# Moving ScalarE copies, projections and a weight search to other places in an attention and experts kernel

**Trace summary.** How to read it: one execution, slowest core, us unless ns; L and a number is a source line. 1 busy time by engine, 2 the same in 40 slices (tenths; PEclk the granted TensorE clock), 3 DMA queues, 4 the chain that set the end, 5 groups by cost and what they waited for, 6 DMA issues and landing times.

```text
span 1729.7 us, 45005 instructions
## 1 busy us (share of the span) xinstructions
PE 1514.9 (88%) x16388; PEld 1089.9 (63%) x16389; DVE 1314.3 (76%) x2967; ACT 1027.5 (59%) x2342; POOL 989.7 (57%) x1597
## 2 busy tenths in 40 slices
PE   8777989889889999998899999988999999889990
PEld 2355666666656776666567766665677666666660
DVE  2587888888778778877887788778877888555556
ACT  1365656656656666666666666666666666556660
POOL 3156764435487676556876765568766443553440
PEclk9999999999999999999999999999999999999995
DMA  6236842221363333212634332126233311347418
GB/s 181 55 89 150 151 75 43 60 55 22 68 117 66 70 63 63 55 22 63 123 66 70 62 64 55 21 62 124 63 67 55 59 32 26 89 137 228 133 41 297
DMA packets 329877, 144.41 MB, mean 83 GB/s; under 512 B 277346, under 2 KB 320389, under 8 KB 329672
## 3 DMA queue, kind: packets, MB, share of 16 engines
q1 hardware_dynamic: 304592, 105.41, 30.5%
q10 hardware_dynamic: 18168, 19.41, 3.7%
q0 software_dynamic: 6912, 16.83, 3.1%
HBM read 47.04 MB, written 29.53 MB: 44 GB/s over the span
## 4 chain that ended last, share of the span: by engine, by line
PE 48%; DVE 26%; ACT 8%; issue 5%; DMA 5%; SPq 2%; POOL 1%; ACTq 0%; DVEq 0%; POOLq 0%
PE of_ps L681 20%; PE s_ps L681 16%; PE t_ps L842 10%; DVE pT L1613 7%; DVE smax L1584 3%; ACT pT L1028 3%; DVE smax L1588 2%; DVE nmax L1595 2%; DMA qT<-work 2%; DVE smax L1566 1%; ACT probs L1155 1%; DVE work L1418 1%; DVE nmax L1592 1%; ACT probs L1160 1%; ACT work L1028 1%
## 5 line engine op out<-in xcount | busy, mean ns | idle before, releaser
L1613 DVE TENSOR_TENSOR pT<-t_ps,pT 128x512 f16<-128x512 f32 (+3 forms) x688 | 409.5, 598 | 164.0 <-ACT pT L1028 160.6
L681 PE MATMUL s_ps<-kT,qT 128*128 128x512 f16 (+3 forms) x2304 | 492.3, 328 | 12.4 <-DMA qT<-work 7.7
L1028 ACT CAST pT<-t_ps 128x512 f16<-128x512 f32 (+3 forms) x688 | 354.5, 515 | 235.1 <-PE t_ps L842 234.5
L842 PE MATMUL t_ps<-id,probs 128*128 128x128 f32 x2304 | 381.3, 280 | 74.7 <-DVE pT L1613 34.7
L842 PEld LDWEIGHTS t_ps<-id,probs 128*128 128x128 f32 x2304 | 256.9, 141 | 178.5 <-issue 90.6
L1155 ACT ACTIVATE probs<-s_ps,nmax,fac 128x640 f32<-128x640 f32 (+3 forms) x256 | 269.0, 1051 | 1.7 <-DVE nmax L1592 1.7
L681 PEld LDWEIGHTS s_ps<-kT,qT 128*128 128x128 f16 x2304 | 219.0, 99 | 80.4 <-DMA qT<-work 8.3
L681 PEld LDWEIGHTS of_ps<-ckv,pT 128*128 128x128 f16 x6912 | 241.1, 98 | 38.8 <-DVE o_sb L1447 8.8
L681 PE MATMUL of_ps<-ckv,pT 128*128 128x64 f16 x6912 | 258.3, 193 | 6.5 <-DVE o_sb L1447 6.1
L681 PE MATMUL of_ps<-weights,xT 128*128 128x512 f16 (+1 forms) x936 | 200.2, 351 | 37.0 <-DVE ks_sb L1405 19.0
L1584 DVE TENSOR_REDUCE smax<-s_ps 128x1 f32<-128x512 f32 (+1 forms) x256 | 157.2, 647 | 3.6 <-PE s_ps L681 3.2
(11 more groups left out here) (224 smaller groups left out, 2444.7 us busy)
## 6 DMA issues: line engine op xcount, KB each, us to landing
wgu_sb<-wgu ACTq DMA_DIRECT2D x8, 704.0 KB, 4.4
work<-lists SPq DMA_DIRECT2D x40, 128.5 KB
qT<-lists SPq DMA_DIRECT2D x40, 128.5 KB, 2.1
x_sb<-x SPq DMA_DIRECT2D x32, 128.0 KB, 2.4
x<-x SPq DMA_DIRECT2D x32, 128.0 KB, 2.5
dense<-den SPq DMA_DIRECT2D x32, 128.0 KB, 2.1
weights<-dense ACTq DMA_DIRECT2D x1, 4096.0 KB, 20.0
qT<-y_exp SPq DMA_DIRECT2D x16, 256.0 KB, 6.8
```

Of the source, the lines that this page charges most:

```text
L681: return pe_.matmul(o, a, b, start=start, stop=stop)
L842: last = pe_.transpose(t_ps[:, h, c * P:(c + 1) * P], probs[:, u % 2, g * L + j * P:g * L + (j + 1) * P], id32[:, :])
L1028: return act.copy(o, i)
L1613: dve.tensor_tensor(pT[:, u % 2, 1, h, 0:w], t_ps[:, h, 0:w], pT[:, u % 2, 0, h, 0:w], ALU.subtract).then_inc(s.lo_p, 1)
```

**Timings so far.**

| what | value |
|---|---|
| time before, median of 3 (lowest to highest) | 1742.45 us (1738.38 to 1745.92) |
| profiled execution, time / span | 1731.52 us / 1729.7 us |
| PE busy | 1514.9 us (88%) |
| DVE busy | 1314.3 us (76%) |
| ACT busy | 1027.5 us (59%) |
| POOL busy | 989.7 us (57%) |
| chain that ended last | PE 48%, DVE 26%, ACT 8%, issue 5%, DMA 5% |
| mean granted TensorE clock | 0.98 of full speed |

**Computes.**

```python
# x: (4, 1024, 256); H=16 heads, latent queries, E=16 experts, top 2
x = x + attn(layernorm(x))      # q = (h @ Wqa) @ Wqb; c_kv, k_pe = h @ Wkva; rope on q_pe and k_pe
                                # causal softmax(q k^T) v, then @ Wo
x = x + ffn(layernorm(x))       # top-2 routing over 16 experts of width 176, softmax weights
                                # plus a shared SwiGLU expert of width 352
```

**Change tried.**

- In the places of the tiles with 16 units (LONG) and with 4 units (THIRD), the projections `pe0`, `pe1`, `q0`, `q1` of tile t+2 are moved: in LONG to one each in units 1 to 4, in THIRD to (1,1), (1,3), (2,1), (2,3). They had begun at (0,3), right behind the latent projection at (0,2).
- ScalarE's copy of the first half of the output (`half_hi`) moves from place 0 to place 2 of its unit in LONG and MIDDLE, that of the other half (`out_hi(p, 1)`, now `other_hi`) from (1,0) to (1,2) in THIRD, MIDDLE and LONG. Place 0 is ahead of the exponential of the next unit, place 2 behind its first half, which in tiles with one head to a unit is all of it.
- ScalarE's copy of the gated rows (`hidden_hi`, now `up_hi`) moves in MIDDLE from (4,2) to (4,3).
- The search for the largest magnitude of the expert weights is cut into 38 pieces of 512 elements (it was 8 of 1408 and 8 of 1024), one each in listed units of tiles 4, 5, 11, 12 and 13 (it was in tiles 4, 5 and 6). The scales and GpSimd's reduction come in tile 14 and 13 instead of 7 and 6, and GpSimd splits the experts in tiles 14, 15, 20 to 23 and 28 to 30.

```diff
-LONG = {"lat": (0, 2), "pe0": (0, 3), "pe1": (1, 2), "q0": (2, 2), "q1": (3, 2), "gate": (5, 2), "up": (6, 2), "out": (7, 2),
-        "half": (8, 3), "half_hi": (9, 0), "down": (10, 2)}
-MIDDLE = {"lat": (0, 1), "pe0": (0, 2), "pe1": (0, 3), "q0": (1, 2), "q1": (2, 2), "gate": (3, 2), "up": (4, 2), "half": (4, 3),
-          "half_hi": (5, 0), "out": (5, 2), "down": (7, 2)}
-THIRD = {**MIDDLE, "lat": (0, 2), "pe0": (0, 3), "pe1": (1, 1), "q0": (2, 0), "q1": (2, 2)}
+LONG = {"lat": (0, 2), "pe0": (1, 2), "pe1": (2, 2), "q0": (3, 2), "q1": (4, 2), "gate": (5, 2), "up": (6, 2), "up_hi": (6, 2),
+        "out": (7, 2), "half": (8, 3), "half_hi": (9, 2), "other_hi": (1, 2), "down": (10, 2)}
+MIDDLE = {"lat": (0, 1), "pe0": (0, 2), "pe1": (0, 3), "q0": (1, 2), "q1": (2, 2), "gate": (3, 2), "up": (4, 2), "up_hi": (4, 3), "half": (4, 3),
+          "half_hi": (5, 2), "other_hi": (1, 2), "out": (5, 2), "down": (7, 2)}
+THIRD = {**MIDDLE, "lat": (0, 2), "pe0": (1, 1), "pe1": (1, 3), "q0": (2, 1), "q1": (2, 3)}
...
         E4 = 4
-        PIECES = [(ga[:, n * E4 * 2 * I_E:(n + 1) * E4 * 2 * I_E], P) for n in range(KD * E // E4)]
-        PIECES += [(gb[0:KE, n * E4 * D:(n + 1) * E4 * D], KE) for n in range(2 * E // E4)]
+        PIECE = 512
+        GU_PIECES, D_PIECES = KD * E * 2 * I_E // PIECE, 2 * E * D // PIECE
+        PIECES = [(ga[:, n * PIECE:(n + 1) * PIECE], P) for n in range(GU_PIECES)]
+        PIECES += [(gb[0:KE, n * PIECE:(n + 1) * PIECE], KE) for n in range(D_PIECES)]
...
-                if due("up", q, t, k, sub):
+                if due("up_hi", q, t, k, sub):
                     hidden_hi(q)
...
-                if has(p) and (k, sub) == (1, 0):
+                if has(t) and due("other_hi", p, t, k, sub):
                     out_hi(p, 1)
...
-            SEARCH = {4: {1: (0, 1), 4: (1, 2), 7: (2, 3), 10: (3, 4), 13: (4, 5)},
-                      5: {1: (5, 6), 4: (6, 7), 7: (7, 8), 10: (8, 9), 13: (9, 10)},
-                      6: {1: (10, 11), 3: (11, 12), 5: (12, 13), 7: (13, 14), 9: (14, 15), 11: (15, 16)}}
+            SEARCH_AT = [(4, k) for k in (0, 4, 5, 8, 9, 11, 13, 15)] + [(5, k) for k in (0, 4, 5, 8, 9, 11, 13, 15)]
+            SEARCH_AT += [(11, k) for k in (0, 3, 5, 6)] + [(12, k) for k in (0, 4, 5, 8, 9, 11, 12, 13, 15)]
+            SEARCH_AT += [(13, k) for k in (0, 4, 5, 8, 9, 11, 12, 13, 15)]
...
-                    if (t, k) == (7, 2):
+                    if (t, k) == (14, 2):
                         expert_scales()
...
+            EXPERTS_IN = {14: [0], 15: [1, 2], 20: [3], 21: [4, 5], 22: [6, 7], 23: [8, 9], 28: [10], 29: [11, 12], 30: [13, 14, 15]}
+
             def experts_in(t):
-                b, i = divmod(t, TB)
-                if b == 0:
-                    return [0] if i == TB - 1 else []
-                if i < TB // 2:
-                    return []
-                e = 1 + 5 * (b - 1) + i - TB // 2
-                return [e, e + 1] if i == TB - 1 else [e]
+                return EXPERTS_IN.get(t, [])
...
-                if t == 6:
+                if t == 13:
```

More of the change, by code:

```diff
@@ L83, in shifted @@
     return UNITS[i] == 2 and u == 0
-LONG = {"lat": (0, 2), "pe0": (0, 3), "pe1": (1, 2), "q0": (2, 2), "q1": (3, 2), "gate": (5, 2), "up": (6, 2), "out": (7, 2),
-        "half": (8, 3), "half_hi": (9, 0), "down": (10, 2)}
-MIDDLE = {"lat": (0, 1), "pe0": (0, 2), "pe1": (0, 3), "q0": (1, 2), "q1": (2, 2), "gate": (3, 2), "up": (4, 2), "half": (4, 3),
-          "half_hi": (5, 0), "out": (5, 2), "down": (7, 2)}
-THIRD = {**MIDDLE, "lat": (0, 2), "pe0": (0, 3), "pe1": (1, 1), "q0": (2, 0), "q1": (2, 2)}
+LONG = {"lat": (0, 2), "pe0": (1, 2), "pe1": (2, 2), "q0": (3, 2), "q1": (4, 2), "gate": (5, 2), "up": (6, 2), "up_hi": (6, 2),
[3 more added lines that the diff above has]
+THIRD = {**MIDDLE, "lat": (0, 2), "pe0": (1, 1), "pe1": (1, 3), "q0": (2, 1), "q1": (2, 3)}
 SECOND = {"lat": (0, 3), "pe0": (1, 1), "half_lo": (1, 1), "pe1": (1, 3), "gate": (2, 0), "up": (2, 1), "out": (2, 2), "q0": (2, 3), "q1": (3, 1),
-          "rope_sum": (3, 0), "half": (3, 0), "half_hi": (3, 1), "rope_hi": (3, 2), "rope_lo": (3, 3), "down": (4, 0)}
+          "rope_sum": (3, 0), "half": (3, 0), "half_hi": (3, 1), "rope_hi": (3, 2), "rope_lo": (3, 3), "down": (4, 0), "up_hi": (2, 1), "other_hi": (1, 0)}
 FIRST_TILE = {"gate": (0, 0), "up": (0, 1), "pe0": (0, 2), "pe1": (0, 3), "lat": (1, 0), "q0": (1, 1), "q1": (1, 2), "out": (1, 3),
-              "rope_sum": (1, 2), "rope_hi": (1, 3), "half": (1, 3), "half_hi": (2, 0), "rope_lo": (2, 0), "down": (2, 0)}
+              "rope_sum": (1, 2), "rope_hi": (1, 3), "half": (1, 3), "half_hi": (2, 0), "rope_lo": (2, 0), "down": (2, 0), "up_hi": (0, 1), "other_hi": (1, 0)}
 START = {**FIRST_TILE, "pe0": (0, 0), "pe1": (0, 1), "lat": (0, 2)}
@@ L194, in build @@
         amax_q = sb("amax_q", [P, 8], F32)
-        amax_e = sb("amax_e", [P, 16], F32)
+        amax_e = sb("amax_e", [P, 40], F32)
         amax_o = sb("amax_o", [P, 8], F32)
@@ L1378, in expert_magnitudes @@
             def expert_magnitudes(first, last):
-                half = KD * E // E4
+                half = GU_PIECES
                 for k in range(KD):
@@ L1390, in expert_magnitudes @@
                     largest(amax[:, A_GU:A_GU + 1], amax_e[:, 0:half])
-                    link(largest(amax[:, A_D:A_D + 1], amax_e[:, half:]))
+                    link(largest(amax[:, A_D:A_D + 1], amax_e[:, half:len(PIECES)]))
                     dve.sem_inc(s.gu_amax, 1)
@@ L1647, in _ @@
             other_scales()
-            SEARCH = {4: {1: (0, 1), 4: (1, 2), 7: (2, 3), 10: (3, 4), 13: (4, 5)},
-                      5: {1: (5, 6), 4: (6, 7), 7: (7, 8), 10: (8, 9), 13: (9, 10)},
-                      6: {1: (10, 11), 3: (11, 12), 5: (12, 13), 7: (13, 14), 9: (14, 15), 11: (15, 16)}}
+            SEARCH_AT = [(4, k) for k in (0, 4, 5, 8, 9, 11, 13, 15)] + [(5, k) for k in (0, 4, 5, 8, 9, 11, 13, 15)]
+            SEARCH_AT += [(11, k) for k in (0, 3, 5, 6)] + [(12, k) for k in (0, 4, 5, 8, 9, 11, 12, 13, 15)]
+            SEARCH_AT += [(13, k) for k in (0, 4, 5, 8, 9, 11, 12, 13, 15)]
+            assert len(SEARCH_AT) == len(PIECES)
             def search(t, at_):
-                if t in SEARCH and at_ in SEARCH[t]:
-                    expert_magnitudes(*SEARCH[t][at_])
+                if (t, at_) in SEARCH_AT:
+                    n = SEARCH_AT.index((t, at_))
+                    expert_magnitudes(n, n + 1)
             def full_blocks():
```

**After the run.** New time over old: 0.9673, so faster.

The changed kernel takes 1687.7 us (median of 4 runs, 1681.54 to 1688.8), the kernel before 1744.18 us beside it (1738.38 to 1746.12). The ratio is 0.9673, with a 95% interval of 0.9645 to 0.97: 3.3% less, about 57 us. The forecast was 1716 us.

What follows compares the result with a forecast made beforehand. TensorE, 88% busy, was taken to bound the attention tiles, with short waits on ScalarE and VectorE added. Gains of 37 us, less 10 us for VectorE, gave 27 us off 1742.45: 1716 us, range 1697 to 1736.

Steps and rivals of the forecast that it cites:

- The exponentials: Attention tiles: with ScalarE's copies behind the exponential, two thirds of TensorE's 34.0 us of waits for exponentials gained, 23 us.
- The projections: Attention tiles: projections a unit apart remove some 13 of 17.0 us that TensorE waits for VectorE's latent read-out.
- The 10 us taken off as given back to VectorE: Attention tiles: VectorE is the next limit, gains partly become TensorE waits for its low halves (already 31.6 us); 10 us subtracted.
- The search: VectorE's search for the largest magnitude: 22.5 us becomes about 26 us in 38 pieces, but spread thinner; about 1 us gained.
- GpSimd's later splitting off the path: GpSimd's later splitting of the experts is off the path; no gain or cost was counted for it.
- The strongest way to the other side: VectorE bounds long tiles: gains return as low-half waits, 38 pieces cost 26 us; about 1755 us (over 0.5% slower: 0.05).

**Why the prediction was too small.**

The direction was right and the size was half: 27 us less were forecast (1716 us), about 57 us less were measured (1687.7 us).

The main cause of the gain is that ScalarE's copies of the output halves no longer stand ahead of an exponential for which TensorE waits. Moving only the copies took the kernel from 1745.8 to 1715.2 us, by ratio 1.5% (18 to 32 us). Moving only the projections gave 0.63% (7 to 15 us), only the search 0.5% (5 to 12 us). By medians these are 30.6 + 11.7 + 8.8 = 51 us; by ratios 45 us. The 5 to 12 us that are left of the 57 come from parts that help each other, as the third point shows. Within the copies' part, units 9 and 10 of the twelve later long tiles (the tiles with 16 units of sequences two to four) became 14.0 us shorter, their unit 1 2.9 us, and the four third tiles 9.7 us.

1. **The exponentials, forecast 23 us as two thirds of 34.0 us of waits: held, perhaps in part by luck.** Measured with the copies alone, the time fell by 25 us by ratio (18 to 32), by 31 us by medians. I held a third back because the copy still takes ScalarE 0.62 us and the division VectorE 0.69 us. At the place itself hardly anything had to be held back: units 9 and 10 of the twelve later long tiles became 1.2 us shorter each, nearly all of the 1.3 to 1.4 us that TensorE had waited there, as what stands behind the exponential is covered by TensorE's own work. The 34.0 us came from an execution 13 us under the median. Three other kernels with these copies and the projections at their old places waited 40.6 to 43.5 us for exponentials, and with the copies moved 15.5 us remained, most of it in units 12 to 14 of the long tiles, where no such copy stands. If the usual executions of the kernel before wait as those three do, which no run shows, the base was read too low and the share at the place itself was too small, and the two made up for each other.

2. **The projections, forecast 13 us out of 17.0 us of waits: held.** The wait for the latent read-out fell to 1.9 us, and alone the move gave 11 us (7 to 15). The 17.0 us were 12.0 us in the tiles with 16 units, 3.1 us in the third tiles of the sequences and 1.9 us in the second tiles. The third tiles, which the prediction calls those with 4 units, have 8; the second ones have 4 units, and there the 1.9 us stayed.

3. **The 10 us taken off as given back to VectorE: the step that failed.** VectorE was busy 76% of the span and TensorE waited for its low halves 31.6 us before, so I took it for the next limit. To the end of attention that wait was 34.1 us with the copies moved and 29.2 us with the projections moved. With the new search alone it fell to 25.8 us, and with everything together it was 30.0 us. So something does come back there, but 2 to 4 us of waits and not 10 us. And the time of the whole fell by more than that of its parts, where I had them add less: 57 us against 45 us by ratio, or 51 us by medians. The place where this shows is ScalarE's copy of the second output half at the head of unit 1, ahead of an exponential. With the projections moved alone, unit 0 of the twelve later long tiles became 22.9 us shorter, but unit 1 rose from 44.9 to 51.4 us, as that copy now held TensorE up. Moving this copy too removes it: with that copy alone put back in the long tiles of the changed kernel the time was 1699.3 instead of 1687.7 us, and unit 1 took 52.2 instead of 43.9 us. With the projections at their old places the copies' move had gained only 2.9 us in those units. That is 5.4 us that only the two moves together give. What the two sums above leave beyond it is within their intervals and was not located.

4. **The search, forecast about 1 us: mechanism missed, 9 us measured.** I priced it by VectorE's sum (22.5 against 26 us) and took its old cost as hidden. The old cost was not hidden: with 14 of the 16 pieces left out, the kernel took 1737.9 us instead of 1745.8 (3 to 9 us by ratio). Unit 8 of tile 4 took 2.24 us with no piece in it, 3.44 us with a piece of 1.58 us, as the next low halves and maxima stand behind it on the same engine, and 2.50 us with a piece of 0.65 us at the same place; in tile 5 these were 2.35, 3.35 and 2.42 us. The new search gained 9 us (5 to 12) though its sum is 3 us larger. It is the length of a piece that does it, not the spreading: the 38 pieces all in the old three tiles (4 to 6) gained 8 us as well (5 to 11). Each piece has a cost of its own: from 1.608 us for 1408 elements and 0.675 us for 512, a reduction costs 1.04 ns an element and 0.14 us beside. The Trainium skill, in "VectorE: DVE Perf Modes", section "The TRN2 errata — SBUF-src ops pay a fixed extra latency per instruction", has the cost of VectorE's operations on SBUF grow by a fixed amount per instruction; these durations agree that a fixed part exists. It is small beside what a long piece costs the engine that waits for it.

5. **GpSimd's later splitting off the path: held as far as it shows.** The new search together with the later splitting gained 9 us (5 to 12), the 38 short pieces in the old tiles, with the splitting where it had been, 8 us (5 to 11). What the splitting itself is worth lies within these intervals.

6. **The strongest way to the other side, that the long tiles are bound by VectorE and 38 pieces cost their whole 26 us:** nothing of it came. In the new kernel tiles 12 and 13, with nine pieces each, took 46.1 and 51.5 us, against 45.4 and 50.0 us for tiles 20 and 21, and 44.9 and 51.0 us for tiles 28 and 29, their like without pieces: about 0.1 us a piece.

What stays open is a part of the size as the profiles show it. The profiled execution of the kernel before lies 13 us under its timed median, so differences between tiles taken from it come out short. In it the last units (11 to 15) of the twelve later long tiles took 169.8 us, in the seven other profiled kernels 176.4 to 180.5 us, and the part behind the last unit of attention 255.0 us, in the others 261.1 to 266.5 us. Most of the second difference is one block of the experts, which took 4.3 us there and 11.7 to 13.2 us in all seven others. Kernels that change only the search have this gap too, so it comes neither from the copies nor from the projections. No second profile of the kernel before was taken that could show whether its usual executions have it.

**What to carry to other kernels.**

When an engine works in program order, ask of each small operation what stands behind it, and not how long it is: a copy of 0.62 us that waited for another engine cost TensorE about 1.3 us in the long tiles, and nearly nothing behind the exponential. Price side work by its longest piece against the slack of a unit, not by its sum alone: three microseconds more work in shorter pieces made the kernel 9 us faster (5 to 12). And before moving work that shortens a unit, look at what waits at the head of the next one; there a part of the gain is given back, unless it is moved too.

**What the runs showed of the hardware.**

In the kernel after, TensorE, VectorE and ScalarE stood still together in the early blocks of the experts, while GpSimd went on issuing its scatters. Timeline rows of that stretch:

```profile
1468.54 0.98 POOL L1978 DMA_INDIRECT y_exp<-probs,qT  x1 [0.31 <-issue]
...
1469.82 0.98 POOL L1978 DMA_INDIRECT y_exp<-probs,qT  x1 [0.30 <-issue]
...
1471.94 0.47 ACT L1249 ACTIVATE probs<-s_ps,fac 128x256 f32<-128x256 f32 x1 [2.99 <-remote]
...
1472.89 0.23 DVE L1484 TENSOR_SCALAR lg_all<-of_ps,wamp 128x16 f32<-128x16 f32 x1 [5.52 <-ACT gate L1105]
...
1474.77 1.46 PE L683 MATMUL s_ps<-wd_sb,work 88*128 x6 [5.50 <-DVE work L1763]
```

From its first product with `wgu_sb` to that of the next block, this block took 11.9 us, in the six kernels of the experiments 11.7 to 13.2 us, and in the profiled execution of the kernel before 4.3 us. ScalarE's 2.99 us end with nothing that the program waits for, and VectorE and TensorE wait behind it. The same kind of gap stands in tile 22 of the kernel with two search pieces, where ScalarE's copy starts 1.6 us after its transposition has ended; in the profiled execution before, the copy follows within 0.1 us. The DMA engines were busy at that place in both, so their load alone does not explain it. Nor does the record of DMA packets show any of the instruction queue during the expert block's gap: between 1465.3 and 1475.2 us it has packets of the program's own two queues alone. The cause of these gaps is open.
